# A mixture-of-experts tail behind a two-layer tower: expert tiles listed in two parts, expert weights loaded in the last block iterations, last routing placed between tiles

## The chip, the cores and the metric

The kernel runs on one core of a Trainium2 chip. The metric is the device time of one execution in microseconds, less is better. Every row below is from one profiled execution. In what follows PE is TensorE, DVE is VectorE, ACT is ScalarE, POOL is GpSimd and SP is SyncE.

## What is computed

The input is 128 sequences of 46 patches with 512 values each, 5,888 tokens in all. An embedding with a layer norm gives 256 features. Two retention layers with a feed-forward net follow, and then a mixture of 8 experts, of which each token uses two:

```python
for i in range(L):                                   # two layers
    xn = layer_norm(x, ln1_scale[i], ln1_bias[i])
    y = group_norm(retention(xn, Wq[i], Wk[i], Wv[i], gammas), ...)
    tmp = xn @ Wg[i]
    x = tmp * sigmoid(tmp) * y @ Wo[i] + x
    x = gelu(layer_norm(x, ...) @ ffn_w1[i]) @ ffn_w2[i] + x
...
probs = softmax(clip(xf @ router_w.T))               # 8 experts
topk_p, topk_i = top_k(probs, 2)
for eid in range(8):
    xe = xf * dense_gate[:, eid:eid+1]
    gate, up = split(xe @ gate_up_w[eid].T)
    out = out + (silu(gate) * up) @ down_w[eid].T
return x + out
```

## The kernel before

**Two phases.** The first phase is a software pipeline over 32 items, 16 blocks of 368 tokens (8 sequences) times 2 layers. Iteration n, from -1 to 35, runs several stages of different items (table STAGES, with function iteration written once per engine): attend of item n, mix (output projection) of item n-1, feed (the feed-forward net, PE 18 us a block) of item n-2, and in the second layer finish and route of item n-3 and place and scatter of item n-4. So iteration 32 has mix and everything behind it, iteration 33 has feed, finish, route, place and scatter, iteration 34 has finish and route of the last block with place and scatter of the last but one, and iteration 35 has only place and scatter of the last block. Two pairs of iterations are hardware loops (LOOPS); the last ones are written out.

**The routing chain of a block.** DVE adds the residual to hb (L1235), takes statistics (L1093, L1097); POOL takes the roots (L1530); DVE makes scales and shifts (L1256 to L1258); ACT normalises into xf (L920); PE turns it (L635) and makes logits with w_rt (L612); DVE shifts the logits (L1364 to L1367), POOL exponentiates them (prob, L1577); DVE ranks the experts in 12 small steps (choose, L1188 to L1227); PE counts the rows with a prefix product (L766); DVE makes row addresses (place, L1378 to L1386) and adds the block's counts to running; POOL writes each token's row of 265 floats to the DRAM buffer expert_rows, six indirect DMAs a block (L1588). Each expert has a region of its own there, filled from its start in the order of the blocks.

**Between the phases** the rows of an expert are padded to whole tiles of 128: DVE computes tail_i (L1405, L1406), POOL writes 8 pads (L1598), DVE computes the table tab (expert and first row of each of 100 tiles, L1408 to L1428). Of these 100, 92 would be enough without padding.

**Expert weights.** For each expert, 1 MB of gate and up weights (w_gu, L991) and 0.5 MB of down weights (w_dn, L992) are loaded from ACT's queue. ACT makes a rounded part (L998) and DVE the remainder (L1392), each once for an expert.

**The second phase** runs the 100 tiles in pairs on two sets of buffers. For a tile SP loads 128 rows (e_in, L568), DVE scales them (prepare_rows, L1444 to L1451), PE turns them (L782), ACT and DVE make the rounded part and the rest (L1010, L1465), PE makes gate and up with 12 matmuls of 512 columns (L795), ACT applies silu (L1014), DVE multiplies (hidden, L1456), PE turns (L803), DVE copies (L1460), PE does the down product (L815), ACT copies the result (L1021) and POOL adds it to out in DRAM through an indirect DMA (L1616), after a copy of the token numbers (index, L1612). Each of POOL's adds waits until the one before has landed.

Instructions on one engine run in the order of the program. SP's ordinary DMAs and their waits are in one order too.

## Time and profile before

| | us |
|---|---|
| median of three runs | 1987.12 |
| range of the runs | 1985.19 to 1989.43 |
| profiled execution, its own time | 1991.53 |
| its span, first to last instruction | 1989.7 |
| PE busy | 1798.6, 90% of the span |

A timeline row gives the start, the length, the engine, the line and what was written from what, and in brackets the idle time before it with the one who ended it. PEclk in the page is the granted TensorE clock as a share of full speed, which is 2.4 GHz; 0.5 is 1.2 GHz.

### The profile page before, as it was taken

What the parts mean: (1) busy time and instruction counts of PE and PEld (TensorE: products, weight loads), DVE (VectorE), ACT (ScalarE), POOL (GpSimd) and SP (SyncE); (2) the same over time, 40 slices, a digit from 0 to 9 for tenths busy, and PEclk for the clock granted to TensorE, in tenths of its full rate; (3) what the DMA queues carried; (4) which work ended last, traced back from release to release, by engine and by line L of the source; (5) the groups of instructions that cost most, each with busy time, mean ns of one, the idle gap of its engine ahead of it and who ended that gap; (6) DMA issues with size and microseconds to landing.
All of it is one profiled execution on the core that took longest, in us unless ns stands there. A gap on an engine that the chain in (4) does not pass through costs nothing.

```text
span 1989.7 us, 52564 instructions
## 1 busy us (share of the span) xinstructions
PE 1798.6 (90%) x18280; PEld 1643.4 (83%) x18281; DVE 1179.3 (59%) x3292; ACT 888.7 (45%) x1853; POOL 949.5 (48%) x1001
## 2 busy tenths in 40 slices
PE   4799999999999998999999999986089999999996
PEld 3699898998989997999988898985068888888885
DVE  5756666566665656666666576664644545444452
ACT  2355454444545564656556565652322222222221
POOL 3544433444434534677677676753623333333333
PEclk8799999999999999999999999997589999999998
DMA  5112111121121101112121221213522333333332
GB/s 193 58 55 70 56 47 48 59 73 55 47 69 49 66 33 60 55 63 79 64 71 55 74 74 58 70 55 143 206 49 48 54 51 51 52 50 54 50 52 32
DMA packets 85567, 131.69 MB, mean 66 GB/s; under 512 B 10640, under 2 KB 67472, under 8 KB 84368
## 3 DMA queue, kind: packets, MB, share of 16 engines
q1 hardware_dynamic: 62432, 86.12, 13.2%
q0 software_dynamic: 19392, 26.69, 7.7%
q10 hardware_dynamic: 3568, 16.25, 2.1%
q8 instruction: 145, 2.38, 0.5%
q14 instruction: 30, 0.25, 0.0%
HBM read 58.93 MB, written 45.98 MB: 53 GB/s over the span
## 4 chain that ended last, share of the span: by engine, by line
PE 69%; ACT 11%; issue 6%; DVE 6%; POOL 3%; DMA 2%; SPq 1%; ACTq 0%; POOLq 0%; DVEq 0%
PE ps L627 30%; PE ps L795 14%; PE ps L815 9%; PE ps L612 7%; PE ps L803 2%; ACT hid_whole L883 2%; ACT hid L888 2%; PE ps L741 2%; ACT xn L920 2%; PE ps L722 2%; PE ps L635 2%; PE ps L782 1%; DMA x_in<-between_layers 1%; DVE stat_embed L1093 1%; ACT resid_xf L920 1%
## 5 line engine op out<-in xcount | busy, mean ns | idle before, releaser
L795 PE MATMUL ps<-w_gu,e_inT 128*128 x1200 | 317.6, 413 | 2.1 <-ACT e_inT L1010 2.1
L627 PE MATMUL ps<-xn2T,w_f 128*128 128x368 f32 x1536 | 305.9, 350 | 9.5 <-POOL xn2T L1538 3.4
L627 PE MATMUL ps<-w_f,hid 128*128 128x256 f32 (+1 forms) x2304 | 297.4, 284 | 13.8 <-ACT hid L888 13.7
L627 PEld LDWEIGHTS ps<-w_f,hid 128*128 128x128 f32 (+1 forms) x2304 | 282.1, 184 | 22.0 <-ACT hid L888 22.0
L627 PEld LDWEIGHTS ps<-xn2T,w_f 128*128 128x128 f32 x1536 | 267.6, 195 | 19.3 <-DVE x_mid L1146 6.6
L795 PEld LDWEIGHTS ps<-w_gu,e_inT 128*128 128x128 f32 x1200 | 227.0, 189 | 54.0 <-issue 2.9
L627 PE MATMUL ps<-xnT,w_att 128*128 128x368 f32 x1152 | 231.8, 357 | 21.7 <-issue 15.7
L627 PEld LDWEIGHTS ps<-xnT,w_att 128*128 128x128 f32 x1152 | 214.6, 204 | 26.1 <-issue 18.8
L1133 DVE TENSOR_TENSOR hid<-hid_whole,hid 128x368 fp32r<-128x368 f32 x256 | 140.3, 549 | 138.4 <-ACT hid_whole L883 138.4
L1616 POOL DMA_INDIRECT out<-e_out,index x100 | 156.5, 1565 | 123.6 <-ACT e_out L1021 102.5
L1456 DVE SCALAR_TENSOR_TENSOR e_hid<-ps,e_gate,e_act 128x512 f32<-128x512 f32 x100 | 75.0, 750 | 234.0 <-PE ps L795 234.0
L888 ACT ACTIVATE hid<-ps 128x368 fp32r<-128x368 f32 x256 | 123.0, 481 | 191.4 <-PE ps L627 188.2
L1538 POOL TENSOR_TENSOR xnT<-xnT_whole,xnT 128x368 fp32r<-128x368 f32 x64 | 56.8, 908 | 287.0 <-ACT xnT_whole L883 287.0
L815 PE MATMUL ps<-w_dn,e_hidT 128*128 x800 | 189.4, 380 | 0.9 <-ACT e_out L1021 0.9
L1248 DVE TENSOR_TENSOR swapped_qk<-swapped_qk,rope 128x736 f32<-128x736 f32 x64 | 68.9, 1079 | 165.0 <-DMA swapped_qk<-qk 165.0
L1545 POOL TENSOR_TENSOR qkr<-qk,rope 128x368 f32<-128x368 f32 x128 | 121.9, 977 | 91.3 <-ACT qk L883 91.0
L815 PEld LDWEIGHTS ps<-w_dn,e_hidT 128*128 128x128 f32 x800 | 144.2, 190 | 17.0 <-issue 1.5
L1612 POOL COPY index<-token_of 128x1 int32 (+1 forms) x100 | 22.1, 221 | 237.1 <-DMA out<-e_out,index 227.0
L883 ACT ACTIVATE qk<-ps 128x368 f32<-128x368 f32 x128 | 58.5, 477 | 156.0 <-PE ps L627 154.9
L883 ACT ACTIVATE hid_whole<-ps 128x368 f32<-128x368 f32 x256 | 123.1, 481 | 0.0
L1570 POOL TENSOR_TENSOR qkr<-qkr,swapped_qk 128x368 f32<-128x368 f32 x128 | 122.1, 984 | 0.9 <-DVE swapped_qk L1248 0.9
L1588 POOL DMA_INDIRECT expert_rows<-resid_xf,pos_i x96 | 101.0, 1052 | 31.0 <-issue 27.1
(189 smaller groups left out, 3181.3 us busy)
## 6 DMA issues: line engine op xcount, KB each, us to landing
swapped_qk<-qk SPq DMA_DIRECT2D x128, 184.0 KB, 2.2
e_in<-expert_rows SPq DMA_DIRECT2D x100, 132.5 KB, 2.1
patches<-in_x SPq DMA_DIRECT2D x16, 736.0 KB, 4.2
w_gu<-in_w_gu ACTq DMA_DIRECT2D x8, 1024.0 KB, 15.0
embedded<-hb SPq DMA_DIRECT2D x16, 256.0 KB, 2.2
between_layers<-x_mid SPq DMA_DIRECT2D x16, 256.0 KB, 2.2
x_in<-between_layers SPq DMA_DIRECT2D x16, 256.0 KB, 2.8
hb<-embedded SPq DMA_DIRECT2D x16, 256.0 KB
```

What stands on the lines that cost most here:

```text
L612: last = pe.matmul(out, a, b, start=n == 0, stop=n == len(pairs) - 1)
L627: last = pe.matmul(out, a, b, start=k == c == 0, stop=k == 2 and c == n - 1)
L795: last = pe.matmul(ps[:, 1 + 2 * n + u, :], e_inT[u][:, x, c], w_gu[:, z, bass.ds(e, 1), c, n * EFF:(n + 1) * EFF].rearrange("p a n -> p ( ...
L815: last = pe.matmul(ps[:, 7, 0:D], e_hidT[u][:, f], w_dn[:, bass.ds(e, 1), f, :].rearrange("p a n -> p (a n)"), start=f == 0, stop=f == EC - 1)
L883: act.activation(out, bk[0:rows, 0:cols], func, **kw).then_inc(free, 1)
L888: act.activation(out, by_seq(bk[:, 0:BLOCK]) if key[0] == "xnT" else bk[:, 0:BLOCK], func, **kw).then_inc(hi_ready["hid" if key[0] == "ffn ...
L1133: dve.tensor_tensor(hid[:, 1, f], hid_whole[:, f % 3], hid[:, 0, f].bitcast(F32), ALU.subtract).then_inc(lo_ready["hid"].sem, 1)
L1456: dve.scalar_tensor_tensor(e_hid[u][:], ps[:, 3 + u, :], e_gate[u][:], e_act[u][:], ALU.mult, ALU.mult).then_inc(e_hid_ready[u].sem, 1)
L1545: signal("attend", pool.tensor_tensor(qkr[:, n].rearrange("p (q t) -> p q t", t=SEQ), qk[:, n].rearrange("p (q t) -> p q t", t=SEQ), cosin ...
L1570: pool.tensor_tensor(qkr[:, n], qkr[:, n], swapped_qk[:, n], ALU.add).then_inc(rotated.sem, 1)
L1588: pool.indirect_dma_start(rows_d, bass.IndirectOffsetOnAxis(pos_i[0:m, n:n + 1], 0), xf[it.parity("scatter")][0:m, j], None).then_inc(scat ...
L1616: pool.indirect_dma_start(out_d, bass.IndirectOffsetOnAxis(index[u][:], 0), e_out[u][:], None, compute_op=ALU.add).then_inc(e_added[u].sem ...
```

## The change

**The tile list comes in two parts.** After block 13 (EARLY = 14 blocks) at least SAFE = (2·14·368 - 8·127)/128 = 72 whole tiles of real rows exist, whatever the routing. first_table, on DVE in iteration 33, lists 72 of them by expert. The other 28 tiles (rest of each expert, then spare ones) are listed by tell_tiles once the last block has been counted, in 16 groups in place of 8. The tiles stay 100.

**The weights move.** load_expert is issued on SP's queue: experts 0 to 2 at the end of iteration 32, 3 at the end of 33, and in iteration 34 experts 4, 5 and 6 near its start, with the first two e_in loads between them, and 7 at its end. The split is in one buffer w_e with gate, up and down of an expert side by side; ACT and DVE split expert 0 in iteration 32, 1 and 2 at 33's start, and so on; 5 to 7 come last. For this the SBUF buffers of the first phase are put in another order (those that are free first lie under the weights).

**The last routing is spread.** PE turns tile 0's rows in iteration 34 ahead of the logits, and goes from the logits straight to tile 0's gate and up. DVE's choose of the last block, place, the counts, the pads' addresses and the second part of the table stand between tiles. POOL's last six scatters and eight pads stand between its adds, two and two. One prefix product on PE stands behind tile 5's turn and waits there until DVE has read it (last_placed), since the down products use the same PSUM bank.

PE, from the last logits on. Before (ps<-either,sq_r is the prefix product, e_x the rows of a tile):

```order
L612 MATMUL ps<-w_rt,resid_xf 128x8 [waits bank_emptied0,bank_emptied3]
L612 MATMUL ps<-w_rt,resid_xf 128x8 x5
L766 MATMUL ps<-either,sq_r 128x32 [waits bank_emptied7,chosen_ready]
L766 MATMUL ps<-so_far,sq_r 128x32
L782 MATMUL ps<-ident,e_x 128x128 [waits e_x_ready0,tab_ready]
```

Now, the same place:

```order
L828 MATMUL ps<-ident,e_x 128x128 [waits e_x_ready0]
L828 MATMUL ps<-ident,e_x 128x128
L678 MATMUL ps<-ident,resid_xf 128x128 [waits bank_emptied1,xf_ready]
...
L655 MATMUL ps<-w_rt,xfT 128x8 [waits bank_emptied0,e_lo_ready0,bank_emptied3]
L655 MATMUL ps<-w_rt,xfT 128x8 x5
L822 TENSOR_LOAD tab [waits tab_ready,bank_emptied0]
```

The prefix product has left this place and the first tile's turn has come ahead of the logits.

DVE at the same point, from the last shift of the logits on. Before, choose (col to so_far) follows at once, then splits of w_gu:

```order
L1367 TENSOR_TENSOR lg<-lg,col 128x24 [waits dve_route]
L1188 TENSOR_REDUCE col<-prob 128x3 [waits exp_ready]
...
L1227 TENSOR_TENSOR so_far<-so_far,either 128x8 [waits dve_route]
L1392 TENSOR_TENSOR w_gu<-w_gu 128x2048 [waits gu_hi] x3
L1375 TENSOR_TENSOR resid_xf<-prob,either 128x3x8
```

Now three splits come first, then the work of tiles, and choose starts only behind tile 3's rows:

```order
L1440 TENSOR_TENSOR lg<-lg,col 128x24 [waits dve_route]
L1469 TENSOR_TENSOR w_e<-w_e 128x2048 [waits gu_hi] x3
L1553 SCALAR_TENSOR_TENSOR e_hid<-ps,e_gate,e_act 128x512 [waits e_up_full0,e_act_ready0]
L1562 TENSOR_TENSOR e_inT<-ps,e_inT 128x256 [waits e_hi_ready1]
...
L1548 TENSOR_TENSOR e_x<-e_x,ln_rows 128x256 [waits e_scaled1]
L1244 TENSOR_REDUCE col<-prob 128x3 [waits exp_ready]
```

Tile 0's product (e_hid) and tile 1's remainder (e_inT) now stand behind the splits of experts 5, 6 and 7.

SP, iterations 32 and 33. Before:

```order
L468 DMA out<-resid_xf 128x2x256 [waits resid_ready]
L468 DMA out<-resid_xf 112x256
L472 DMA hb<-embedded 128x2x256 [waits h_normed,resid_ready]
L472 DMA hb<-embedded 112x256
```

Now:

```order
L474 DMA out<-resid_xf 128x2x256 [waits resid_ready]
L474 DMA out<-resid_xf 112x256
L597 DMA w_e<-in_w_gu 128x2048 [waits bank_emptied2,bank_emptied3,gated]
L598 DMA w_e<-in_w_dn 128x1024
...
L478 DMA hb<-embedded 128x2x256 [waits h_normed,resid_ready]
```

Six weight DMAs now stand between the store of iteration 32 and the load of hb for iteration 33.

The core of the diff:

```diff
+EARLY = 14
+SAFE = (TOP * EARLY * BLOCK - EXPERTS * (P - 1)) // P
...
+                if it.n == LAST:
+                    full(w, ("ffn1", 7), back=1)
+                    load_expert(4)
+                    sp.wait_ge(tab_ready, 1)
+                    sp.wait_ge(scattered.sem, 96 * EARLY)
+                    load_tile(0, 0)
+                    load_tile(1, 1)
+                    full(w, ("ffn2", 2), back=1)
+                    load_expert(5)
+                    load_expert(6)
...
+                if it.n == ITEMS:
...
+                    for e in range(3):
+                        load_expert(e)
+                if it.n == ITEMS + 1:
+                    w.at(lo_ready["xn2T"], DC)
+                    load_expert(3)
+                if it.n == LAST:
+                    full(w, ("logits", 0))
+                    load_expert(7)
...
+            even(0)
+            pe.wait_ge(e_out_ready[1].sem, 1)
+            pe.wait_ge(chosen_ready.sem, BLOCKS)
+            prefix(ps[:, 7, 0:4 * EXPERTS]).then_inc(last_counted, 1)
+            pe.wait_ge(last_placed, 1)
+            odd(0)
...
-            run(act, iteration)
-            split_experts(*GU_LAST)
+            run(act, iteration)
+            split_experts(5, EXPERTS)
             swish(0, 0)
...
+                if it.n == LAST:
+                    dve.wait_ge(tab_ready, 1)
+                    prepare_rows(0, 0, 0)
...
+                if it.n == ITEMS + 1:
+                    split_experts(1, 3)
+                    first_table()
+                if it.n == LAST:
+                    split_experts(4, 5)
+                    rows_lo(0, 0)
+                    prepare_rows(1, 1, 0)
...
+                if it.n == LAST:
+                    split_experts(5, EXPERTS)
+                    return choose
...
+                if it.n == ITEMS + 1:
+                    split_experts(3, 4)
...
+            odd(0)
+            for k in range(6):
+                choose(k)
+            even(0)
+            for k in range(6, 12):
+                choose(k)
+            odd(1)
+            iteration(Iteration(LAST + 1))
+            even(1)
+            count_rest()
+            odd(2)
+            ends = weigh_rest()
+            even(2)
+            tell_tiles(SAFE, TILES, 2 * EXPERTS, ends)
...
+            scatter(final, range(0, 2))
+            even(1)
+            scatter(final, range(2, 4))
+            odd(1)
+            scatter(final, range(4, 6))
+            pool.wait_ge(tail_ready, 1)
+            even(2)
+            pad_tails(0)
```

## Rows read from the trace of the kernel before

**Rows 1.** Stretches: us, PE, PEld, DVE, ACT, POOL busy, clock, DMA share, GB/s

```profile
1379.30:1450.80 71.50, 5.52 (x23) 4.54 (x22) 35.06 (x81) 19.53 (x18) 36.43 (x25) 0.51 0.57 222
1465.00:1500.00 35.00, 35.00 (x177) 29.61 (x175) 17.74 (x49) 9.89 (x21) 11.53 (x13) 1.00 0.29 50
1382.90:1415.80 32.90, 4.83 (x20) 4.25 (x20) 12.05 (x33) 18.89 (x16) 13.18 (x8) 0.50 0.95 388
```

**Rows 2.** Timeline of PE, from the last feed to the first and last tiles

```profile
1370.47 8.74 PE L627 MATMUL ps<-w_f,hid 128*128 128x256 f32 x72
...
1396.17 2.73 PE L612 MATMUL ps<-w_rt,resid_xf 128*128 128x8 f32 x12 [0.75 <-ACT resid_xf L883]
...
1449.41 0.66 PE L782 MATMUL ps<-ident,e_x 128*128 128x128 f32 x2 [40.82 <-DVE e_x L1451]
1450.83 5.48 PE L795 MATMUL ps<-w_gu,e_inT 128*128 x12 [0.75 <-ACT e_inT L1010]
...
1457.22 3.06 PE L795 MATMUL ps<-w_gu,e_inT 128*128 x12 [0.67 <-ACT e_inT L1010]
...
1964.95 3.16 PE L795 MATMUL ps<-w_gu,e_inT 128*128 x12
```

**Rows 3.** The chain that ended last, in order of time, between the phases

```profile
1384.23 15.37 issue
...
1428.70 7.19 POOL expert_rows L1598
...
1442.52 2.60 DMA expert_rows<-padding,tail_i
```

**Rows 4.** Timeline of ACT

```profile
1392.30 1.58 ACT L920 ACTIVATE resid_xf<-hb,lowered_finish,rstd_finish 128x256 f32<-128x256 f32 x3 [20.79 <-issue]
...
1413.94 1.91 ACT L998 ACTIVATE w_gu<-w_gu 128x2048 fp32r<-128x2048 f32 x1 [3.26 <-DMA w_gu<-in_w_gu]
...
1450.59 1.28 ACT L1014 ACT_TABLE_LOAD   x1
```

**Rows 5.** Timeline of SP's queue: the load of hb for iteration 33; the tiles' rows

```profile
1333.98 0.92 SPq L472 DMA_DIRECT2D hb<-embedded  x2
...
1446.26 53.68 SPq L568 DMA_DIRECT2D e_in<-expert_rows  x13
```

**Rows 6.** Timeline of DVE

```profile
1347.99 0.96 DVE L1235 TENSOR_TENSOR hb<-hb,x_mid 128x768 f32<-128x768 f32 x1
...
1379.71 0.96 DVE L1235 TENSOR_TENSOR hb<-hb,x_mid 128x768 f32<-128x768 f32 x1
...
1384.42 0.15 DVE L1258 SCALAR_TENSOR_TENSOR sunk<-mv_finish,rstd_finish 128x3 f32<-128x3 f32 x1
...
1403.83 0.18 DVE L1188 TENSOR_REDUCE col<-prob 128x3 f32<-128x24 f32 x1 [4.28 <-POOL prob L1577]
...
1407.85 6.73 DVE L1392 TENSOR_TENSOR w_gu<-w_gu 128x2048 fp32r<-128x2048 f32 x3
...
1416.15 4.49 DVE L1392 TENSOR_TENSOR w_gu<-w_gu 128x2048 fp32r<-128x2048 f32 x2
...
1422.99 1.04 DVE L1419 TENSOR_TENSOR past<-small,cum 1x800 f32<-1x800 f32 x1
```

**Rows 7.** Timeline of POOL: scatters of the last block; the last two adds

```profile
1417.06 2.22 POOL L1588 DMA_INDIRECT expert_rows<-resid_xf,pos_i  x1 [3.88 <-DVE pos_i L1386]
...
1421.77 0.93 POOL L1588 DMA_INDIRECT expert_rows<-resid_xf,pos_i  x1 [0.30 <-issue]
...
1976.27 1.56 POOL L1616 DMA_INDIRECT out<-e_out,index  x1 [0.83 <-POOL index L1612]
...
1981.23 1.56 POOL L1616 DMA_INDIRECT out<-e_out,index  x1 [0.83 <-POOL index L1612]
```

**Rows 8.** Groups between 1470 and 1960 us: count, busy, mean ns, idle before

```profile
L1616 POOL DMA_INDIRECT out<-e_out,index x94 | 147.0, 1564 | 100.1 <-ACT e_out L1021 80.7 <-POOL index L1612 13.3 <-issue 6.1
...
L1456 DVE SCALAR_TENSOR_TENSOR e_hid<-ps,e_gate,e_act 128x512 f32<-128x512 f32 x95 | 71.3, 750 | 220.6 <-PE ps L795 220.6
```

More of the change, by code:

```diff
@@ L86, in parity, with run @@
         return (self.n - STAGES[stage][0]) % 2
-def run(engine, body):
+def run(engine, body, end=ITERATIONS[-1] + 1):
     n = ITERATIONS[0]
-    while n in ITERATIONS:
+    while n < end:
         if n in LOOPS:
@@ L187, in plan_ring @@
         for stage, key in group_order():
-            if Iteration(n).has(stage):
+            if Iteration(n).has(stage) and (n, key[0]) != (LAST, "prefix"):
                 plan[n, key] = (where[key], uses[where[key]])
@@ L231, in buf @@
             return sb(name, shape, dt, one)
-        tm = sb("tm", [P, 3, D], where=one)
-        sq_m = sb("sq_m", [P, 2, P], where=one)
-        sq_r = sb("sq_r", [P, 2, P], F32R, one)
-        before_me, ones = sq_r[:, 0], sq_r[:, 1]
-        x_mid_both = buf("x_mid", [P, 2, 3, D])
-        x_mid = [x_mid_both[:, k] for k in range(2)]
-        hb = buf("hb", [P, 3, D])
-        resid_xf = buf("resid_xf", [P, 6 * D + 6 * ROW])
-        resid = resid_xf[:, 0:3 * D].rearrange("p (j d) -> p j d", d=D)
@@ L288, in build @@
         th = buf("th", [P, DC, BLOCK])
+        v = buf("v", [P, PAIRS, D])
+        pt = buf("pt", [P, 4, PAIRS * 2 * SEQ])
+        swapped_qk = buf("swapped_qk", [P, 2 * DC, BLOCK])
+        ysq = buf("ysq", [P, 2, PAIRS * P])
+        gvar, ghalf, groot, gtmp = (buf(f"g{k}", [P, 32], I32 if k == "half" else F32) for k in ("var", "half", "root", "tmp"))
+        v_mean = buf("v_mean", [P, 16])
+        w_o = buf("w_o", [P, LAYERS, DC, D])
+        x_in = [buf(f"x_in{k}", [P, 3, D]) for k in range(2)]
@@ L568, in load_tile, with load_two @@
                 sp.dma_start(e_in[u][:], rows_d[bass.ds(row, P), :]).then_inc(e_loaded[u].sem, 16)
[L571 to L573 removed]
+            run(sp, iteration)
+            def load_two(i):
                 for u in range(2):
@@ L600, in iteration @@
                     pe.wait_ge(w_o_in, 16)
-                order = (key for stage, key in group_order() if it.has(stage))
+                order = (key for stage, key in group_order() if it.has(stage) and (it.n, key[0]) != (LAST, "prefix"))
                 def start(key):
@@ L759, in iteration, with prefix @@
                     ffn2(2)
-                if it.has("route"):
+                if it.has("route") and it.n < LAST:
                     w.next(chosen_ready)
                     bk, done = start(("prefix", 0))
-                    for m, cols in enumerate((either, so_far)):
-                        last = pe.matmul(bk[:, 0:4 * EXPERTS], (before_me, ones)[m], cols[:].rearrange("p j e -> p (j e)"), start=m == 0, stop=m == 1)
-                    last.then_inc(done, 1)
+                    prefix(bk[:, 0:4 * EXPERTS]).then_inc(done, 1)
+                if it.n == LAST:
+                    left(w, ("logits", 0))
                 assert next(order, None) is None
-            run(pe, iteration)
-            pe.wait_ge(tab_ready, 1)
+            def prefix(out):
+                for m, cols in enumerate((either, so_far)):
+                    last = pe.matmul(out, (before_me, ones)[m], cols[:].rearrange("p j e -> p (j e)"), start=m == 0, stop=m == 1)
+                return last
             def expert(t):
@@ L1376, in place @@
                 dve.tensor_copy(xf_new[:, :, D:D + 1], number[:].unsqueeze(2))
-                bk, free = full(w, ("prefix", 0), back=1)
+                if it.n == LAST + 1:
+                    dve.wait_ge(last_counted, 1)
+                    bk, free = ps[:, 7, 0:4 * EXPERTS], last_placed
+                else:
+                    bk, free = full(w, ("prefix", 0), back=1)
                 link(dve.tensor_tensor(pos[:], bk[:, 0:24].rearrange("p (j e) -> p j e", e=8), running[:].unsqueeze(1).broadcast_to([P, 3, 8]), ALU.add))
@@ L1468, in _ @@
             half = TILES // 2
-            prepare_rows(0, 0, 0)
-            rows_lo(0, 0)
-            prepare_rows(1, 1, 0)
+            run(dve, iteration, LAST)
+            choose = iteration(Iteration(LAST))
             hidden(0, 0)
@@ L1474, in _, with odd @@
             prepare_rows(2, 0, 1, 1)
-            with dve.Fori(0, half - 2) as i:
+            def odd(i):
                 hidden(1, i)
```

322 lines of the change are left out of this document (198 added, 124 removed).

## The prediction

> **What bounds the kernel now.** I read the stretches first. From 1465 us on PE is busy for 35.00 of 35.00 us at full clock, and so it stays through the tiles [rows 1]: only PE work or PE's start can move that phase. Between the phases PE is busy for 5.52 of 71.5 us at a clock of 0.51 [rows 1]. That hole is the largest in the run, and nothing off PE matters unless it widens or narrows it. Then I read PE's timeline for the two ends of the hole: the last feed product starts at 1370.47 and lasts 8.74 us, to 1379.2; the first tile's rows are turned at 1449.41 after 40.82 us of idle time, which a DVE step on e_x ended; tile 0's gate and up take 5.48 us at the low clock, tile 1's 3.06 us, from 1457.22 to 1460.28 [rows 2]. From there on one tile follows another.
>
> Then I asked the chain of waits and the queues what fills the hole. It is one long serial path: ACT issues sixteen weight DMAs before it normalises the last block (20.79 us idle, called issue; xf done at 1393.88) [rows 4]; PE's logits end at 1398.9 [rows 2]; POOL's exponential, then DVE's ranking from 1403.83, three splits, placing, two splits, counts from 1420.64 and the table [rows 6]; POOL writes the last block and eight pads, one of which takes 7.19 us [rows 3]; SP asks for tile 0's rows at 1446.26 [rows 5]. The weights themselves move at 388 GB/s in all, with the DMA engines 95% busy, from 1383 to 1416 [rows 1].
>
> **What the change does to that path.** Tile 0 no longer needs the last block, since 72 whole tiles are fixed after block 13. So I follow the new order, event by event, in the time of the profiled execution.
>
> *Iteration 33 starts later.* SP's queue now holds the loads of experts 0 to 2 (3 x 1.5 MB, 4.72 MB) ahead of the load of hb that stood at 1333.98 [rows 5], right behind a store begun 1.1 us earlier. With the store, hb itself (0.38 MB each) and a block's scatter (0.6 MB while they last) this is 6.1 MB; at 0.40 MB/us, between the 388 GB/s of the stretch and its share of 0.95 [rows 1], that is 15.2 us, and with 1.5 us to land hb is there at 1349.6 to 1350. DVE wants it at 1347.99 [rows 6]: +1.9 us. The bounds are 0 (hb is served between the weight packets) and +5 (0.33 MB/us). ACT's splits of experts 1 and 2 (1.91 us each [rows 4]) end near 1349, 1 us after the feed's first copy wanted ACT; that lies beside the wait for hb. DVE's splits of 1 and 2 (2.24 us each, 6.73 for three [rows 6]) and first_table stand ahead of the first remainder of hid. I cost first_table at 2.4 us for counts and sums (1420.64 to 1422.99) and 3.5 us for the table (one 1x800 step 1.04 us [rows 6]; now four of 1x576 and some short ones): 5.9 us. sunk of iteration 33 comes some 6.4 us after hb's addition, at 1356.4, so DVE reaches hid at about 1366.8. ffn2 starts at 1370.47 + 1.9 [rows 2], PE needs those remainders 2 us into it, at 1374.3, and DVE's eight take 0.7 us each, to 1372.5, so PE does not see it: 0. If it did, the price would be up to 3 us.
>
> *The last iteration starts later.* The split of expert 3 stands between DVE's ranking and the last two additions to x_mid. Most of it lies under PE's last feed product; +0.7 us is left. hb's addition then starts at 1379.71 + 1.9 + 0.7 = 1382.3.
>
> *The last block's chain.* From that addition to sunk it is 4.9 us (1379.71 to 1384.57) [rows 6]. prepare_rows of tile 0 now stands before it, 1.2 us, and its rows must have come: block 13's scatter is about 5 us later than before (its exponential waits for the logits' shift, behind first_table), ends at about 1380 to 1382.4, and the rows can be used 5 to 7 us behind it (the last pad's DMA starts to land at 1442.52, SP asks at 1446.26, tile 0's rows are scaled at 1449.41 [rows 2, 3, 5]). I take +1.2 for both together, of 0.3 to 3. sunk is ready at 1388.4. ACT normalises at once now (it no longer issues DMAs): 1.6 us, 1390.0. From xf to the end of the logits it was 5.0 us (1393.88 to 1398.90) [rows 2, 4]; with front(0,0) in between I take 5.4: 1395.4. In before that end was at 1398.9.
>
> Here a row and a rule differ on the scatter's last piece. An indirect DMA of POOL takes 0.93 us alone and 2.22 us where it meets a DVE split that began at 1416.15 [rows 6, 7]; by that the split of expert 3 holds POOL's last piece to its own end, and tile 0's rows come 1 to 2 us later. The Trainium skill (SBUF — State Buffer, Who interferes with whom) infers that a tensor_tensor takes only the read side of the shared port pair, and so leaves descriptor generation alone. By that those 1 to 2 us fall away and the total would be about 1940. The row decides here.
>
> *The weights' end.* SP issues expert 7 behind the logits, at 1396; store and gate/up weights, 1.43 MB, take 3.6 us and 1.7 us to land: 1401.3. ACT splits it (1.91 [rows 4]) to 1403.2, DVE to 1405.5; ACT's table load (1.28 [rows 4]) and silu end at 1405.2. Behind these stand tile 0's product and tile 1's remainder, so although PE may do tile 0's gate and up from 1395.6 to 1401, tile 1's begin at about 1405.7. Behind 4.7 us of idle time I take them at the low clock, 5.48 us as tile 0's row [rows 2]: they end at 1411.2. In before it was 1460.28. **Gain: 49.1 us.** At full clock it would be 3.06 us and a gain of 51.5.
>
> *What the spread work costs.* DVE's idle time before a tile's product is 220.6/95 = 2.3 us [rows 8]; what stands between two tiles is free up to that, and roughly 1 us more, which PE does not need at once. The ranking takes 4.0 us (1403.83 to 1407.85) [rows 6] in two halves: free. The prefix product and placing make PE wait: product, DVE's two reads, and the signals, by the steps of the same kind 1.1 us (placing in whole is 1.57 us, 1414.58 to 1416.15 [rows 6]). Counts 1.5 us, free; sums over 16 groups about 2.8 us, +0.5; the second table, 4 steps of 1x448 and five short ones, about 3.8 us, +1.4. Together **+3.0 us**. The bounds are +1.1 and, were all of the 13.7 us of DVE exposed, +13.7. POOL's 14 indirect DMAs stand two and two where POOL waited for an add to land: 2 x (0.93 + 0.30) = 2.5 us [rows 7] in a gap of about 2.3. POOL falls behind by 1 to 4 us. ACT waits for an add only two tiles later, about 5 us of slack, and POOL wins it back: two adds at the end are 4.96 us apart [rows 7], while PE's tile takes 5.18 us (tile 1 to tile 99: (1964.95 - 1457.22)/98 = 5.18 [rows 2]). So 0, bounds 0 and 17.
>
> **Sum.** 49.1 - 3.0 = 46.1 us. The profiled execution takes 1991.5 us, 4.4 us above the median of 1987.1; the hole is the same in each, so I take the gain off the median: 1941.0 us. The bounds of the known parts give a gain of 39 to 53, times from 1934 to 1948.
>
> **Rivals.**
>
> *The spread work is exposed.* Each piece delays the engine by more than its gap, because the waits between dependent small steps and POOL's lag add up. For: POOL has 100.1 us of idle time before its 94 adds, about 1 us each, and in 13.3 us of it its own index copy, not ACT, ended the wait [rows 8]; it has almost nothing to give. Against: the gap while an add lands is idle too. Price: DVE's 13.7 us in place of 3.0 gives 1952; with POOL's 17 us it would be 1969. About 1957 in the middle.
>
> *The loads hold the last blocks.* hb for iterations 33 and 34 and tile 0's rows all stand behind weights in one queue. If these moved at 200 GB/s, 4.72 MB would take 11.8 us more, and expert 7's part 3.6 us more: gain 31, 1956. Against it stand the 388 GB/s of the same loads [rows 1].
>
> *The hole closes further.* hb isn't late, tile 1 meets the full clock and DVE's work fits its gaps: 49.1 + 1.9 + 2.4 + 1.5 = 54.9, 1932.
>
> *Slower than before.* POOL's chain of adds becomes the bound for all tiles. Each add waits for the one before to land; with 4.96 us at best and 5.18 us for PE [rows 2, 7] only 0.22 us lie between. From 5.18 + 46/99 = 5.64 us a tile on the gain is gone; at 5.9 us a tile it would be 1941 + 99 x 0.72 = 2012. What could do it is an add that meets the tiles' DMAs differently once the last scatters are not done before; but those are over after eight tiles, and nothing in a later tile changes.
>
> **Chances.** The forecast 0.64, the exposed work 0.15, the deeper gain 0.10, the held blocks 0.08, slower 0.03. The range of 1930 to 1957 leaves out the slower case, the far half of the two bad ones and little else, some 0.15. A change of 0.2%, 4 us, is about what a measurement of this kernel can tell from none. Faster by more 0.96, the same 0.01, slower 0.03.
>
> **What would show it.** After: PE's first gate and up of a tile at about 1395 and the second at about 1405, with DVE's split of expert 7 or ACT's as the one that ended the wait; hb's addition in iteration 33 at 1350, released by the DMA, in place of 1347.99; one wait of 1 us on PE between tile 5's turn and tile 2's down product; tiles from the tenth on with PE 100% busy. Wrong would be: PE idle for more than 12 us between the logits and tile 1; PE waits that sum to more than 5 us in tiles 2 to 9; adds of POOL with a distance above 5.3 us in the later tiles; or a lower clock for longer in iteration 33.

## The result, and the profile after

The changed kernel takes **1938.84 us** (median, 1936.4 to 1942.79) against 1987.17 us (1985.19 to 1989.43) for the kernel before on the same chip: a ratio of 0.9758, 95% interval 0.9738 to 0.9779. The forecast was 1941.0 us. The profiled execution has a span of 1938.4 us, against 1989.7: 51.3 us less. The medians differ by 48.3 us, and by the interval of the ratio that is 44 to 52.

Not all of those 51.3 us belong to the change. The last place at which both kernels do the same thing in the same order is the turn of xn at the head of iteration 33. PE's timeline of the kernel before has it at

```profile
1347.48 0.85 PE L635 MATMUL ps<-ident,xn 128*128 128x128 f32 x6
```

and PE's timeline of the changed kernel, from there through the hole to its end, reads (start, duration, engine, line, operation, names, count, idle time before and its releaser):

```profile
1342.41 0.85 PE L678 MATMUL ps<-ident,xn 128*128 128x128 f32 x6
1346.87 1.84 PE L670 MATMUL ps<-xn2T,w_f 128*128 128x368 f32 x4 [3.60 <-ACT xn2T_whole L949]
...
1383.43 0.69 PE L828 MATMUL ps<-ident,e_x 128*128 128x128 f32 x2 [5.81 <-DVE e_x L1548]
...
1387.50 2.73 PE L655 MATMUL ps<-w_rt,xfT 128*128 128x8 f32 x12 [0.75 <-ACT xfT L949]
1391.92 5.17 PE L842 MATMUL ps<-w_e,e_inT 128*128 x12 [1.69 <-issue]
...
1402.48 5.03 PE L842 MATMUL ps<-w_e,e_inT 128*128 x12 [5.17 <-DVE w_e L1469]
...
1408.83 3.06 PE L842 MATMUL ps<-w_e,e_inT 128*128 x12 [0.67 <-ACT e_inT L1065]
...
1422.67 0.26 PE L818 MATMUL ps<-either,sq_r 128*128 128x32 f32 x1
...
1424.53 1.99 PE L862 MATMUL ps<-w_e,e_hidT 128*128 x8 [1.48 <-issue]
...
1922.25 1.99 PE L862 MATMUL ps<-w_e,e_hidT 128*128 x8 [0.68 <-ACT e_out L1076]
```

So 5.07 us (1347.48 - 1342.41) were there before the turn, where both kernels give PE the same work. The kernels below, whose iterations up to here are the same as the changed kernel's or nearly so, come to this turn anywhere from 1344 to 1352 us; so I put the 5.07 us down to how one execution of the first phase ran. From here on I compare the **stretch from this turn to the start of the last add**. POOL's timeline has the last adds of the changed kernel:

```profile
1925.14 1.57 POOL L1742 DMA_INDIRECT out<-e_out,index  x1 [0.83 <-POOL index L1738]
...
1930.07 1.57 POOL L1742 DMA_INDIRECT out<-e_out,index  x1 [0.83 <-POOL index L1738]
```

The stretch is 1981.23 - 1347.48 = 633.75 us before [rows 7] and 1930.07 - 1342.41 = 587.66 us after: **46.1 us** gained.

How to read PE's rows: in place of one idle stretch of 40.82 us and a tile 0 at 1449.41 [rows 2], there are waits of 5.81, 1.69 and 5.17 us. Tile 0's gate and up stand at 1391.92, right behind the last block's logits; tile 1's end at 1407.51, which is 1412.58 in the clock of before (+5.07), where before ended them at 1460.28. Two of the 12-matmul groups (5.17 and 5.03 us against 3.06) ran at the low clock. The stretch view (us; PE, PEld, DVE, ACT, POOL busy; granted clock; DMA share; GB/s), first of the hole that is left, then of the tiles, says the same:

```profile
1377.55:1408.80 31.25, 16.05 (x53) 12.47 (x52) 18.67 (x44) 13.41 (x17) 14.73 (x11) 0.62 0.59 210
1465.00:1500.00 35.00, 35.00 (x178) 29.64 (x177) 17.96 (x49) 9.57 (x21) 12.23 (x13) 1.00 0.34 53
```

The hole was 71.5 us with 5.52 us of PE work [rows 1]; it is 31.25 us with 16.05.

What ends it now is the load and split of expert 7. In the chain that ended last (start, duration, what) its last links are

```profile
1390.32 7.71 DMA w_e<-in_w_gu
1398.06 1.92 ACT w_e L1061
...
1400.00 2.30 DVE w_e L1469
...
1402.48 5.03 PE ps L842 x12
```

Expert 7's whole tiles are the last of the 72 in the list. Tile 1 doesn't need its weights; they hold it because the splits stand ahead of tile 0's silu on ACT and of tile 0's product on DVE.

Iteration 33 is the other place. PE waits 3.60 us there for ACT's copies of xn2T (row above; 0.98 us in before), and DVE waits for hb, in its timeline:

```profile
1346.33 0.96 DVE L1291 TENSOR_TENSOR hb<-hb,x_mid 128x768 f32<-128x768 f32 x1 [3.08 <-DMA hb<-embedded]
...
1378.14 0.96 DVE L1291 TENSOR_TENSOR hb<-hb,x_mid 128x768 f32<-128x768 f32 x1
```

### The profile page after: what moved, and what is told of

It is laid out like the page before. It is cut to its first block, busy times and chain, and to the rows that moved or that the text cites. A ratio compares the mean times of both kernels' runs of the same rounds, so it can differ in the third digit from the quotient of the medians.

```text
span 1938.4 us, 52543 instructions
## 1 busy us (share of the span) xinstructions
PE 1797.3 (93%) x18280; PEld 1640.7 (85%) x18281; DVE 1182.4 (61%) x3318; ACT 887.2 (46%) x1853; POOL 947.8 (49%) x1001
## 3 DMA queue, kind: packets, MB, share of 16 engines
q8 instruction: 146, 2.39, 0.5%
## 4 chain that ended last, share of the span: by engine, by line
PE 68%; ACT 12%; DVE 8%; issue 6%; DMA 3%; SPq 2%; POOL 1%; ACTq 0%; POOLq 0%; DVEq 0%
PE ps L670 29%; PE ps L842 14%; PE ps L862 9%; PE ps L655 7%; PE ps L849 2%; PE ps L788 2%; ACT hid_whole L949 2%; ACT hid L954 2%; ACT xn L988 2%; PE ps L769 2%; PE ps L678 2%; DVE stat_embed L1149 1%; PE ps L828 1%; DMA x_in<-between_layers 1%; ACT resid_xf L988 1%
## 5 line engine op out<-in xcount | busy, mean ns | idle before, releaser
L842 PE MATMUL ps<-w_e,e_inT 128*128 x1200 | 319.0, 415 | 7.5 <-DVE w_e L1469 5.2
L842 PEld LDWEIGHTS ps<-w_e,e_inT 128*128 128x128 f32 x1200 | 228.7, 191 | 59.3 <-issue 8.1
L862 PE MATMUL ps<-w_e,e_hidT 128*128 x800 | 189.5, 380 | 2.4 <-issue 1.5
L862 PEld LDWEIGHTS ps<-w_e,e_hidT 128*128 128x128 f32 x800 | 144.2, 190 | 18.6 <-issue 3.2
L1069 ACT ACTIVATE e_act<-ps,e_gate 128x512 f32<-128x512 f32 x100 | 68.9, 689 | 99.8 <-PE ps L842 99.8
```

What stands on the lines that cost most here:

```text
L842: last = pe.matmul(ps[:, 1 + 2 * n + u, :], e_inT[u][:, x, c], w_e[:, bass.ds(e, 1), at:at + EFF].rearrange("p a n -> p (a n)"), start=k = ...
L862: last = pe.matmul(ps[:, 7, 0:D], e_hidT[u][:, f], w_e_raw[:, bass.ds(e, 1), at:at + D].rearrange("p a n -> p (a n)"), start=f == 0, stop= ...
L1069: act.activation(e_act[u][:], ps[:, 1 + u, :], ACT.Silu, scale=e_gate[u][:]).then_inc(e_act_ready[u].sem, 1)
```

## The experiments

All kernels here compute the whole output. "Stretch" is the one defined above, from each kernel's profiled run; ratios are to the kernel before on the same chip. In the diffs, - is the changed kernel. Five executions run the same instructions from the turn of xn to tile 0's down product (changed, after_again, prefix_bank5, index_first, prefix_index), and need 69.97 to 70.87 us for them: differences of a stretch below 1 us are not to be read. The ratios of neighbours differ by less than their intervals in places; there the stretch decides, and the ratios only confirm the larger steps.

| kernel | ratio (95% interval) | stretch, us | against the changed kernel |
|---|---|---|---|
| before | 1 | 633.75 | +46.1 |
| changed | 0.9758 (0.9738 to 0.9779) | 587.66 | |
| after_again | 0.9765 (0.9726 to 0.9805) | 587.92 | +0.3 |
| wait_for_all | 0.9917 (0.9890 to 0.9945) | 617.95 | +30.3 |
| weights_late | 0.9816 (0.9779 to 0.9853) | 598.85 | +11.2 |
| routing_first | 0.9826 (0.9783 to 0.9869) | 598.51 | +10.9 |
| splits_between | 0.9763 (0.9737 to 0.9789) | 585.55 | -2.1 |
| prefix_bank5 | 0.9772 (0.9747 to 0.9798) | 590.84 | +3.2 |
| hb_first | 0.9744 (0.9715 to 0.9773) | 587.45 | -0.2 |
| combined | 0.9738 (0.9715 to 0.9762) | 581.98 | -5.7 |
| index_first | 0.9758 (0.9728 to 0.9787) | 587.21 | -0.5 |
| prefix_index | 0.9780 (0.9752 to 0.9807) | 586.19 | -1.5 |
| splits_index | 0.9715 (0.9687 to 0.9744) | 580.68 | -7.0 |
| combined_index | 0.9689 (0.9666 to 0.9712) | 575.29 | -12.4 |

**First, the parts of the change taken back one at a time.** The theory is the prediction's: most of the gain comes from tile 0 no longer waiting for the last block, and the early weights and the spread routing are what lets it.

after_again is the changed kernel once more, as the measure for the others.

> The changed kernel once more, beside the kernel before, with a second trace. By the steps of the prediction the gain lies between the phases alone, about 46 us in one execution and the same in the median, so 1939 +- 3 us. The two traces at hand also differ by 5 us in the first phase, where the change moves only buffers. If that is the layout's doing, this trace has its scores of iteration 31 again some 5 us earlier than the kernel before (at 1292, not 1297). If it is only one execution against another, it lies anywhere within those 5 us.

It gave 1944.97 us with 1991.96 for before. PE has the scores of iteration 31 at 1294.19 us, against 1291.92 in the first trace of the same kernel and 1297.24 in before: it lies between the two, as one execution against another does, and the layout isn't needed to explain the 5 us. Its PE waits 5.33 us for the split of expert 7 and 1.42 us at the prefix product.

wait_for_all keeps the early weights and puts tile 0 behind the last block, all of its routing (in one piece again), and the pads:

```diff
             run(pe, iteration)
-            pe.wait_ge(tab_ready, 1)
-
+            pe.wait_ge(chosen_ready.sem, BLOCKS)
+            prefix(ps[:, 7, 0:4 * EXPERTS]).then_inc(last_counted, 1)
+            pe.wait_ge(last_placed, 1)
+            pe.wait_ge(tab_ready, 2)
+            turn_in(0, 0)
             gate_up(0, 0, 0)
```

> Weights stay where the change put them, but tile 0's rows wait for the whole last routing, all scatters and pads, as in the kernel before; the list in two parts is only filled early. My theory: most of the gain is that tile 0 no longer waits for the last block. Ranking, placing, counts and table end on DVE about 13 us after the split of expert 7 (1402.3), the last six scatters and eight pads take 7.6 + 10.2 us on POOL, rows can be used 6 us behind them: tile 1's gate and up end near 1443, 36 us later than in the changed kernel, less 2 us of stalls that go: 1973 us. Rival: the gain is the early weights, and the routing would fit beside them; then below 1950.

1975.79 us. The stretch grows by 30.3 us, where 34 were expected. PE's timeline shows the hole of before again, ending 14 us earlier:

```profile
1408.81 0.36 PE L809 MATMUL ps<-either,sq_r 128*128 128x32 f32 x1 [14.58 <-DVE so_far L1272]
...
1435.05 0.66 PE L819 MATMUL ps<-ident,e_x 128*128 128x128 f32 x2 [25.67 <-DVE e_x L1532]
```

30 of the 46 us are lost when tile 0 waits for the last block again, though the weights are as early as in the changed kernel.

weights_late leaves the order and asks for experts 0 to 6 at one go in the last iteration, with all splits behind the blocks:

```diff
-                    load_expert(5)
-                    load_expert(6)
+                    for e in range(7):
+                        load_expert(e)
...
             run(act, iteration)
-            split_experts(5, EXPERTS)
+            split_experts(0, EXPERTS)
```

> All else as the changed kernel, but the weights of experts 0 to 6 are requested where those of 5 and 6 are now (near 1381), 7 behind the logits, and all eight splits come where the last three do. My theory: 12.6 MB at 0.37 to 0.40 MB/us need 32 to 34 us, so DVE's last split ends near 1416 in place of 1402.3; iterations 33 and 34 win back 4 us, as hb no longer waits. Net +11 us: 1950. Rival, the early weights cost as much as they bring (hb late, splits in the way): 1938 or less.

1957.28 us. SP's queue shows a part: the store of the last block is issued at 1391.69 and blocks SP for 7.89 us, so expert 7 is asked for at 1399.69.

```profile
1391.69 7.89 SPq L474 DMA_DIRECT2D out<-resid_xf  x2
1399.69 1.60 SPq L582 DMA_DIRECT2D w_e<-in_w_gu  x1
```

The two traces have different clocks. From the turn of xn (1348.53 here) expert 7 is asked for after 51.16 us, against 47.91 in the changed kernel: 3.3 us later. The larger part is the queue behind the issue. The load lands 16.48 us after it was asked for, in place of 7.71, with the DMA engines fully busy at 408 GB/s meanwhile. Together that is 12.0 us. The early weights have a price too: from the turn of xn to that of tile 0's rows it is 37.58 us here and 41.02 in the changed kernel (40.37 in after_again), so the blocks run some 3 us faster when no weights stand in their way. Tile 1 waits 19.80 us on PE for the last split:

```profile
1420.62 4.34 PE L827 MATMUL ps<-w_e,e_inT 128*128 x12 [19.80 <-DVE w_e L1442]
```

routing_first leaves the early weights and the early tile 0, but does the last block's choosing, placing, counts, sums and table in one piece ahead of tile 0's product, and POOL's 14 scatters and pads ahead of its first add:

```diff
             choose = iteration(Iteration(LAST))
+            for k in range(12):
+                choose(k)
+            iteration(Iteration(LAST + 1))
+            count_rest()
+            tell_tiles(SAFE, TILES, 2 * EXPERTS, weigh_rest())
             hidden(0, 0)
```

> All else as the changed kernel, but the last routing is in one piece again: on DVE, ranking, placing, counts and second table stand between the split of expert 7 and tile 0's product; on POOL all six scatters and eight pads stand ahead of the first add. My theory: DVE's 12.5 us of steps are then exposed, less the 2 us of stalls that the spread work costs: +11 us, 1950. Rival, spreading brings nothing since PE waits for DVE in the tiles as well: within 2 us of 1939.

1956.07 us: 11 us of DVE's work come onto PE's path when it isn't spread. PE has two waits, of 9.79 and 5.66 us, where the changed kernel has one of 5.17 and one of 1.48. POOL has no part in it: its first add stands 3.1 us behind the first down product, as in the changed kernel.

```profile
1409.96 0.39 PE L818 MATMUL ps<-either,sq_r 128*128 128x32 f32 x1 [9.79 <-DVE so_far L1282]
...
1419.49 3.78 PE L842 MATMUL ps<-w_e,e_inT 128*128 x8 [5.66 <-DVE e_inT L1561]
```

The three shares, 30, 11 and 11, add to more than 46, as they must: in wait_for_all the routing isn't spread either.

**Then, the waits that are left.** If the reading of the hole is right, each has a cure and a price.

splits_between moves the splits of experts 5 to 7 behind tiles of the loop:

```diff
             run(act, iteration)
-            split_experts(5, EXPERTS)
             swish(0, 0)
...
-            with dve.Fori(3, half - 2) as i:
+            late = [5, 6, 7]
+            for i in range(3, 5):
+                for part in (odd, even):
+                    part(i)
+                    if late:
+                        split_experts(late[0], late.pop(0) + 1)
+            with dve.Fori(5, half - 2) as i:
```

> The changed kernel, but the splits of experts 5, 6 and 7 on ScalarE and VectorE stand one by one behind tiles in the loop (ScalarE's behind the first three pairs, VectorE's behind tiles 7, 8 and 9) and no longer ahead of tile 0's product. Theory (what is left of the hole between the phases ends with expert 7's load and split, which tile 0's product waits for on VectorE's and ScalarE's queues): tile 1's gate and up start 5 to 7 us earlier than in the changed kernel, straight behind tile 0's, and PE's wait for the split (5.17 us) is gone; time about 6 us under the changed kernel's, ratio to the kernel before about 0.973. Rival (the clock or tile 0's own product is as late for another reason, the 5 us come back as another wait): no change, ratio 0.976.

The ratio didn't move (0.9763). Yet PE's rows do what the theory says:

```profile
1386.01 0.69 PE L828 MATMUL ps<-ident,e_x 128*128 128x128 f32 x2 [6.44 <-DVE e_x L1553]
...
1394.97 5.48 PE L842 MATMUL ps<-w_e,e_inT 128*128 x12 [2.17 <-issue]
...
1401.39 3.07 PE L842 MATMUL ps<-w_e,e_inT 128*128 x12 [0.67 <-ACT e_inT L1065]
...
1405.96 3.06 PE L842 MATMUL ps<-w_e,e_inT 128*128 x12 [0.71 <-ACT e_inT L1065]
```

The wait for w_e is gone, tile 1 runs at full clock, and from the turn of tile 0's rows to tile 2's gate and up it is 19.95 us in place of 25.40 (1408.83 - 1383.43): 5.45 us won, 2.1 of them left at the end. The loss is on POOL. Its timeline has, beside the moved splits,

```profile
1441.26 2.81 POOL L1753 DMA_INDIRECT out<-e_out,index  x1 [0.83 <-POOL index L1749]
1444.38 0.98 POOL L1734 DMA_INDIRECT expert_rows<-padding,tail_i  x1 [0.30 <-issue]
1445.66 2.34 POOL L1734 DMA_INDIRECT expert_rows<-padding,tail_i  x1 [0.30 <-issue]
...
1461.62 1.61 POOL L1753 DMA_INDIRECT out<-e_out,index  x1 [0.84 <-POOL index L1749]
1465.57 0.36 POOL L1749 COPY index<-token_of 128x1 int32 x1 [2.35 <-DMA out<-e_out,index]
1466.77 1.58 POOL L1753 DMA_INDIRECT out<-e_out,index  x1 [0.83 <-POOL index L1749]
```

and DVE's timeline

```profile
1440.30 2.28 DVE L1474 TENSOR_TENSOR w_e<-w_e 128x2048 fp32r<-128x2048 f32 x1
...
1444.88 2.28 DVE L1474 TENSOR_TENSOR w_e<-w_e 128x2048 fp32r<-128x2048 f32 x1
...
1465.47 0.42 DVE L1553 TENSOR_TENSOR e_x<-e_x,ln_rows 128x256 f32<-128x256 f32 x1
```

That puts POOL's adds 8.8 us behind PE's down products (1461.62 - 1452.79 at tile 8), against 4.3 in the changed kernel (1460.19 - 1455.87). It hardly comes back: at tile 40 and at tile 80 the lag is 8.0 us. The groups of POOL between 1465 and 1930 us (count, busy, mean ns, idle before and what ended it), of splits_between:

```profile
L1753 POOL DMA_INDIRECT out<-e_out,index x90 | 142.8, 1587 | 77.1 <-POOL index L1749 44.0 <-DVE token_of L1547 30.0 <-issue 3.1
L1749 POOL COPY index<-token_of 128x1 int32 x90 | 24.2, 269 | 220.5 <-DMA out<-e_out,index 220.5
```

and of the changed kernel:

```profile
L1742 POOL DMA_INDIRECT out<-e_out,index x90 | 141.0, 1567 | 88.1 <-ACT e_out L1076 48.3 <-POOL index L1738 35.0 <-issue 4.9
L1738 POOL COPY index<-token_of 128x1 int32 x90 | 23.6, 262 | 212.2 <-DMA out<-e_out,index 185.8 <-DVE token_of L1542 26.4
```

In the changed kernel some of the idle time is ended by ACT's e_out, that is by PE: POOL has caught up. In splits_between none is: each add waits for the one before to land. A turn of POOL's chain is (142.8 + 77.1 + 24.2 + 220.5)/90 = 5.16 us, and PE's tile takes 5.18 us; at 0.02 us a tile a lag of 8.8 us isn't won back in 90 tiles.

That the two are so near isn't because POOL's chain can't go faster. The changed kernel's adds behind tile 8 follow each other in 4.93 to 4.96 us, beside DVE's tiles, and the lag falls from 4.3 to 3.4 us by tile 12:

```profile
1464.13 0.18 POOL L1738 COPY index<-token_of 128x1 int32 x1 [2.34 <-DMA out<-e_out,index]
1465.15 1.58 POOL L1742 DMA_INDIRECT out<-e_out,index  x1 [0.83 <-POOL index L1738]
...
1470.08 1.57 POOL L1742 DMA_INDIRECT out<-e_out,index  x1 [0.83 <-POOL index L1738]
```

With the larger lag the index copy falls beside DVE's scaling of the next rows (e_x, rows above), and takes 0.36 to 0.44 us there in place of 0.18. So how long a turn is depends on the lag itself. Why it settles at PE's pitch, in prefix_bank5 too, where the copies are short and the landings long (2.55 us), stays open.

prefix_bank5 frees PE from waiting until the rows are placed:

```diff
-            pe.wait_ge(e_out_ready[1].sem, 1)
+            pe.wait_ge(e_hidT_ready[0].sem, 2)
...
-            prefix(ps[:, 7, 0:4 * EXPERTS]).then_inc(last_counted, 1)
+            prefix(ps[:, 5, 0:4 * EXPERTS]).then_inc(last_counted, 1)
+            down(2, 0, 1, 1)
+            gate_up(5, 1, 2)
             pe.wait_ge(last_placed, 1)
```

> The changed kernel, but the prefix product of the last 256 rows is written to PSUM bank 5, which TensorE's own next work does not need at once, so that TensorE no longer waits for VectorE to have placed the rows before it goes on with tile 3. Theory (the bubble of 1.9 us, a pitch of 7.06 us in place of 5.19 at this tile, is the wait for a bank): the bubble goes, time 1.9 us under the changed kernel's, ratio to the kernel before about 0.975. Rival (the bubble is the product itself and the turns round it): under 0.5 us of it goes, ratio 0.976.

The bubble is gone from PE (the down product now follows the prefix at once, at 1428.40), and the stretch is 3.2 us longer. Again it is POOL: at tile 96 its add stands some 7 us behind the down product, against 3.1 in the changed kernel. Its timeline has one wait for an add to land that wasn't there before, at an index copy:

```profile
1444.58 0.18 POOL L1742 COPY index<-token_of 128x1 int32<-128x1 int32 x1 [1.21 <-DMA out<-e_out,index]
```

and at the end PE's last down product waits 2.31 us, not 0.68, for an e_out buffer that POOL holds (PE's timeline):

```profile
1927.80 3.59 PE L862 MATMUL ps<-w_e,e_hidT 128*128 x8 [2.31 <-ACT e_out L1080]
```

hb_first asks for hb ahead of experts 0 to 2:

```diff
+                    load(sp, h_d, it.n + 1 - 3 - BLOCKS, hb, h_back.sem)
                     for e in range(3):
                         load_expert(e)
```

> The changed kernel, but SyncE asks for block 15's hb tile ahead of the weights of experts 0 to 2 and no longer behind them. Theory (iteration 33 is late because hb lands behind 4.72 MB of weights): VectorE's add of hb no longer waits 3.1 us, and iteration 33 ends 2 to 3 us earlier; time 2 us under the changed kernel's at best, ratio to the kernel before about 0.975. Rival (the weights' splits, not hb, set iteration 33: ScalarE's copy of xn2T waits behind split 2, which waits for its own load): the add of hb comes early, TensorE's wait for xn2T stays at 3 us and more, and the time is the changed kernel's.

The rival was right about PE. DVE adds hb without a wait, but PE's wait for ACT's copy grows from 3.60 to 6.82 us, since ACT's splits of experts 1 and 2 wait for their own loads, now further back in the queue:

```profile
1355.49 2.15 PE L675 MATMUL ps<-xn2T,w_f 128*128 128x368 f32 x5 [6.82 <-ACT xn2T_whole L954]
```

combined has the three edits, and takes the splits of experts 1 and 2 off the head of iteration 33.

> The changed kernel with the three edits together (splits of experts 4 to 7 between tiles, prefix product in bank 5, hb ahead of the weights), and the splits of experts 1 and 2 taken off the head of iteration 33 on ScalarE and VectorE. Theory: the waits add up since they lie one behind the other on the path: 6 us at expert 7's split, 2 at the prefix, 3 at the head of iteration 33, 11 us in all, ratio to the kernel before about 0.970. Rival (splits moved later land beside GpSimd's scatters or hold the tiles of the loop): 5 us or less, ratio 0.973 or more.

Half: 5.7 us of the stretch. From the turn of xn to that of tile 0's rows it takes 37.73 us, against 41.02 in the changed kernel and 40.2 to 41.1 in the others with the same code there: 2.5 to 3.4 us shorter. (combined_index, with the same code there, takes 35.52 us, so a single trace doesn't fix this gain well.) The rest is lost on POOL as above: an add of 3.26 us and a pad of 2.93 beside the splits, and a lag of 8 us in the loop.

**Last, POOL's chain itself.** If it is what took those gains, shortening it must give them back. The index buffer has two halves, so the copy needn't wait for the add before:

```diff
                 pool.wait_ge(e_noted[u].sem, r + 1)
-                if before is not None:
-
-                    pool.wait_ge(e_added[1 - u].sem, before)
                 pool.tensor_copy(index[u][:], token_of[:, bass.ds(t, 1)]).then_inc(index_ready[u].sem, 1)
                 pool.wait_ge(index_ready[u].sem, r + 1)
                 pool.wait_ge(e_out_ready[u].sem, r + 1)
+                if before is not None:
+
+                    pool.wait_ge(e_added[1 - u].sem, before)
```

> The changed kernel, but GpSimd copies a tile's token numbers into its index buffer ahead of its wait for the landing of the add before, and no longer behind it (the buffer has two halves). That takes the copy and the step behind it, 0.2 to 0.4 and 0.5 us, off the chain of adds (5.17 us from add to add, against TensorE's 5.19 from tile to tile). Measured from the turn of xn in iteration 33 to the last add (587.7 us in the changed kernel, which leaves out how the first phase ran). Theory (in the changed kernel GpSimd's chain only just keeps up, and sets no more than the last two tiles): the last adds follow each other in 4.3 us in place of 4.95, the stretch shrinks by 1.5 to 2 us, ratio to the kernel before about 0.975. Rival (GpSimd's chain sets the whole second phase of the changed kernel): 4 us or more go.

> The kernel with the prefix product in bank 5, with the same edit of GpSimd's index copy. Theory (what bank 5 took off TensorE's path was lost on GpSimd, which fell 4 us behind at the scatters and has a pitch of 5.17 against 5.19 us, so that it never caught up): with a pitch of 4.3 it catches up within ten tiles, the stretch from the turn of xn in iteration 33 to the last add goes from 590.8 to 584 us (587.7, less 1.9 for the bubble, less 1.8 for the last two adds). Rival (bank 5 costs elsewhere, on TensorE): 589 us, the gain of the index alone.

> The kernel with the splits of experts 5 to 7 behind tiles, with the same edit of GpSimd's index copy. Theory (TensorE's 5.4 us were won, and lost again since VectorE's splits slowed GpSimd's operations beside them to 2.3 to 2.8 us and its chain never caught up): the stretch goes from 585.6 to 580.5 us (587.7, less 5.4 for the split, less 1.8 for the last two adds). Rival (the gain was lost on TensorE or VectorE): 584 us.

> The combined kernel with the same edit of GpSimd's index copy. Theory: all the gains reach the end, 3.3 us in iteration 33, 5.4 at the split of expert 7, 1.9 at the prefix, 1.8 at the last adds: the stretch from the turn of xn in iteration 33 to the last add goes from 582.0 (combined) to 575 us, against 587.7 in the changed kernel, ratio to the kernel before about 0.969. Rival (GpSimd is not what holds it): 580 us and a ratio of 0.973.

On the changed kernel the edit does next to nothing, 0.5 us: the last adds are 4.66 and 4.69 us apart in place of 4.93, not 4.3 as I had put it. On the others it gives back 4.7 us (prefix_bank5), 4.9 (splits_between) and 6.7 (combined; 1.0 us of these lies ahead of tile 0's down product, where POOL has added nothing yet), where it could only give 0.5 if POOL weren't the bound. The groups of splits_index between 1465 and 1910 us show the releaser change sides:

```profile
L1753 POOL DMA_INDIRECT out<-e_out,index x87 | 136.6, 1570 | 292.0 <-ACT e_out L1076 248.4 <-DMA out<-e_out,index 31.8 <-issue 11.8
L1746 POOL COPY index<-token_of 128x1 int32 x87 | 66.6, 766 | 0.0
```

Now ACT's e_out ends 248.4 of 292.0 us: POOL waits for PE again, and its lag falls from 8.4 us at tile 8 to 3.3 at tile 20 and stays there. splits_index has 580.68 us (580.5 expected) and combined_index 575.29 (575). prefix_index missed: 586.19 in place of 584. Against index_first bank 5 is worth 1.0 us at the end (587.21 - 586.19). From tile 0's down product to tile 3's PE needs 15.99 us, against 17.35: 1.4 us are won at the prefix. But tile 0's down product stands 70.87 us behind the turn of xn, against 70.15, over the same code; those 0.7 us are the difference of two executions, as above. combined_index, at 1928.87 us (1928.38 to 1936.32), ratio 0.9689, has the lowest ratio and the shortest stretch here. Its interval lies clear of the changed kernel's, and overlaps that of splits_index. One caution, argued and not run: with the splits inside the loop, a routing that left the first experts nearly empty could ask PE for an expert whose split stands behind that tile on DVE, and the kernel would hang; a version to keep has to bound that.

## Why the prediction came out

The total was right and the mechanism was the one forecast: tile 0 without the last block, the early weights, the spread routing. Of the steps several were off in size. The gain at tile 1 was 1.4 us less than forecast, and what came behind it cost 1.4 us less; that the sum is 46.1 us all the same is luck. In the clock of before (+5.07 us):

- *Iteration 33, +1.9 forecast.* hb's addition stands at 1346.33 + 5.07 = 1351.40 in place of 1347.99: **+3.4**, the term was mis-sized, inside the bounds of 0 to 5. And it wasn't hb alone: ACT's splits of experts 1 and 2, which I put beside the wait for hb, stand there behind their own loads, and hold PE for 3.60 us, against 0.98 before; hb_first shows that they do so when hb doesn't.
- *The last iteration.* hb's second addition at 1378.14 + 5.07 = 1383.2 (1382.3 forecast), 3.5 us later than before, so the split of expert 3 cost 0.1 us of its 0.7. The end of the logits is at 1387.50 + 2.73 + 5.07 = 1395.3 (1395.4). So 1.0 us came back between the two: block 13's scatter was over in time, from hb's addition to the end of sunk it was 5.5 us and not 6.1, and from xf to the logits' end 5.0 and not 5.4.
- *The weights' end.* Asked for at 1395.4 (1396 forecast), expert 7 landed 7.7 us later and not 5.3: 1403.1 against 1401.3. This is the step that missed by most; the split behind it lasted as expected. I had counted the store and expert 7 alone, at 0.40 MB/us. In the trace the DMA engines are 94% busy or more from 1380.90 to 1398.06, at 349 to 363 GB/s in all, so other transfers were still on their way when expert 7 was asked for; which of them took how much isn't shown. Tile 1's gate and up began at 1407.55 (1405.7 forecast), at the low clock as forecast, 5.03 us and not 5.48. Gain at tile 1: 1460.28 - 1412.58 = **47.7** against 49.1.
- *Spread work, 3.0 forecast.* From tile 1's end to the last down product it is 514.7 us against 513.3 before: **1.4**. PE's one visible bubble is at the prefix product, 1.5 us of idle time (1.1 forecast); the sums cost nothing and the table about 0.1, where I had 0.5 and 1.4. DVE's slack between tiles was larger than I allowed.
- *POOL, 0 forecast.* 0.2 us at the end. For this kernel the reason I gave (POOL wins a lag back, since 4.96 is less than 5.18) holds: it fell behind by 1.2 us more than its usual 3.1 and won nearly all of it back by tile 12, at 4.93 to 4.96 us a turn. It doesn't hold for every lag: from splits_between's 8.8 us a turn takes 5.16, and 8.0 us stayed.

47.7 - 1.4 - 0.2 = 46.1, against 49.1 - 3.0 = 46.1.

Of the rivals: *the spread work is exposed* (priced at 11 us more than forecast for 13.7 us of DVE) is what routing_first does, and it costs 11. *The loads hold the last blocks* happened in part, by 1.5 us in iteration 33 and 1.8 at expert 7; weights_late, without those loads, shows the blocks some 3 us faster. *Slower, by POOL's chain of adds* didn't come true, but it named the resource that decides about the next edit. *The hole closes further* is splits_index: tile 1 at full clock and no wait for w_e.

On the split beside an indirect DMA I let the row decide, and expected block 13's last piece to be held to the end of the split of expert 3. In the changed kernel it wasn't: the piece began 0.20 us ahead of the split, and took 0.93 us as alone. In splits_between the same piece began inside the split and took 2.00 us, and tile 0's rows were turned no later for it (40.22 us behind the turn of xn, against 41.02). So the 1 to 2 us that I expected from it didn't come. The delay as such is real: block 14's second piece, which began inside the split of expert 4, took 2.39 us. The two splits (of experts 3 and 4) in DVE's timeline of the changed kernel:

```profile
1375.16 2.28 DVE L1469 TENSOR_TENSOR w_e<-w_e 128x2048 fp32r<-128x2048 f32 x1
...
1383.51 2.28 DVE L1469 TENSOR_TENSOR w_e<-w_e 128x2048 fp32r<-128x2048 f32 x1
```

and POOL's timeline:

```profile
1374.96 0.93 POOL L1718 DMA_INDIRECT expert_rows<-resid_xf,pos_i  x1 [0.30 <-issue]
...
1384.24 2.39 POOL L1718 DMA_INDIRECT expert_rows<-resid_xf,pos_i  x1 [0.30 <-issue]
...
1391.68 5.52 POOL L1699 TENSOR_TENSOR prob<-euler,lg 128x24 f32<-128x24 f32 x1
```

The Trainium skill (SBUF — State Buffer, Who interferes with whom) infers that descriptor generation isn't held up by a tensor_tensor. These runs don't bear that out where the tensor_tensor began first: 2.39 us against 0.93. They don't tell what of the indirect DMA is held, its reading of the row addresses or its descriptors.

## What to carry to other kernels

When a hole is a serial chain, ask of each link whether the work at its end needs it: tile 0 needed neither the last block nor expert 7, and 30 us were lost when it had to wait for the last block again. Before you take a small wait off the bounding engine, look at the engine behind it: how far it lags, and how long its turn is at that lag. Where the turn is near the bounding engine's pitch, a gain on the first engine is kept only if the second has lost nothing, and a copy moved ahead of a wait can be worth more than the wait you were after. With executions that differ by 5 to 10 us in a phase that nobody touched, measure the edit from a common event in the trace, and let the timed ratio confirm the sum.

## What the runs showed of the hardware

- A DVE split (fp32r TENSOR_TENSOR of 128x2048) that has begun holds up an indirect DMA of POOL for nearly the whole time that they overlap: split 1440.30 to 1442.58 and an add from 1441.26, overlap 1.32 us, add 2.81 us against 1.6 us otherwise (+1.2); split 1444.88 to 1447.16, pad from 1445.66, overlap 1.50 us, pad 2.34 against 0.96 (+1.4). One that began first isn't held: the piece at 1374.96 overlaps a split by 0.73 us and takes 0.93, the pad at 1444.38 by 0.48 and takes 0.98. The exponential of 128x24 on POOL takes 4.2 to 4.4 us and, beside two splits, 5.52.
- SP's issue of a store took 7.89 us behind fourteen weight DMAs asked for in 8.8 us, where it takes 0.9 otherwise. Here a queue that was asked for too much blocked its engine, and not only the data.
- The lag of POOL's chain of adds behind PE shrinks by 0.24 us a tile at 4.3 us (turn 4.93 to 4.96 us), and hardly at 8 us (turn 5.16 us, against PE's 5.18): it stayed at 8.0 from tile 40 to tile 80.
